# Output projection pipelined over three tiles and all engines, its weights loaded during attention, in an eight-core transformer layer

## The diff under test

- wo is loaded by GpSimd during attention, into `B1all`, which attention doesn't use; the transposed input of the FFN gets a tensor of its own.
- The output bias is no longer added by VectorE: it is split into three bf16 rows in the first block and enters as one more matmul with three rows, once for each 512 columns.
- The work on a tile is spread. VectorE takes the first statistics directly from PSUM, the second ones from the residual tile, and quantises; GpSimd works out scale and shift of both norms and adds the residual; ScalarE applies both norms. Four PSUM banks hold the projection instead of two.
- VectorE's program of one step is the first statistics of tile t, the second ones of t-1 and the quantisation of t-2; TensorE transposes tile t+1 ahead of projecting t, and ScalarE does the first norm of t ahead of the second one of t-1.
- The diagonal matrices are no longer loaded: VectorE makes them at the start of the FFN, 96 operations of 128x128.

```diff
-    boB = alloc("boB", [128, D], F32, side="right")
+    bo3 = alloc("bo3", [3, D], BF16, side="right")
+    ones3 = alloc("ones3", [3, 128], BF16, side="right")
...
-    x3T = B1all.ap().rearrange("p (c t) -> p c t", t=T + 2)
...
-            for i, dst in enumerate((bvB, bvB, boB, boB)):
-                off = (i % 2) * 512
+            for i in range(2):
                 e.wait_ge(bias_mm, i + 1)
-                e.tensor_copy(dst[:, off:off + 512], pbc[i % 2][:, :]).then_inc(bias_out, 1)
+                e.tensor_copy(bvB[:, i * 512:(i + 1) * 512], pbc[i][:, :])
+            for i in range(3):
+                n = dve.inc(e.tensor_copy(bopart[i][:, :], borow[:, :]))
+                e.wait_ge(dve.sem, n)
+                if i < 2:
+                    n = dve.inc(e.tensor_tensor(borow[:, :], borow[:, :], bopart[i][:, :],
+                                                ALU.subtract))
+                    e.wait_ge(dve.sem, n)
+            e.engine_nop().then_inc(bias_out, 1)
...
+    wosb = [B1all[:, c * D:(c + 1) * D] for c in range(NC)]
+    wo_in = sem("wo_in")
...
+        @blk.gpsimd
+        def _(e):
+            for c in range(NC):
+                e.dma_start(out=wosb[c], in_=dw["wo"][c * 128:(c + 1) * 128, :]
+                            ).then_inc(wo_in, 16)
...
+    x3Tall = alloc("x3Tall", [128, NC * (T + 2)], BF16)
+    x3T = x3Tall.ap().rearrange("p (c t) -> p c t", t=T + 2)
...
+    def first_norm(t):
+
+
+        return max(2 * t, 1)
+
+    def second_norm(t):
+        return min(2 * t + 3, 2 * NT)
...
+                    e.wait_ge(x2_norm, t - 2)
...
+            def o_transpose(t):
+                if t >= 1:
+                    e.wait_ge(o_ev, t)
+                for c in range(NC):
+                    ins = e.transpose(ptrO[:, c * 128:(c + 1) * 128],
+                                      B2[t][:, c * 128:(c + 1) * 128], iden[:])
+                ins.then_inc(o_tr, 1)
+
+            def o_project(t):
+                e.wait_ge(o_ev, t + 1)
+                if t >= 2:
+                    e.wait_ge(o_norm, 2 * (t - 1))
+                for ofs in range(2):
+                    out = po4[2 * (t % 2) + ofs][:, :]
+                    for c in range(NC):
+                        e.matmul(out, oT[t % 2][:, c * 128:(c + 1) * 128],
+                                 wosb[c][:, ofs * 512:(ofs + 1) * 512],
+                                 start=(c == 0), stop=False)
+                    ins = e.matmul(out, ones3[:, :], bo3[:, ofs * 512:(ofs + 1) * 512],
+                                   start=False, stop=True)
+                    ins.then_inc(o_mm, 1)
...
+            o_transpose(0)
+            e.wait_ge(wo_in, 16 * NC)
             for t in range(NT):
+                if t + 1 < NT:
+                    o_transpose(t + 1)
+                o_project(t)
+                if t >= 3:
+                    x3_transpose(t - 3)
+            for t in range(NT - 3, NT):
+                x3_transpose(t)
+
+        @blk.scalar
+        def _(e):
+            def o_evict(t):
+                e.wait_ge(o_tr, t + 1)
                 if t >= 2:
...
+                    e.wait_ge(o_mm, 2 * (t - 1))
+                e.copy(oT[t % 2][:, :], ptrO[:, :]).then_inc(o_ev, 1)
+
+            def norm1(t):
+                e.wait_ge(ln_ab, first_norm(t))
+                if t >= 1:
+                    e.wait_ge(x2_done, t)
                 for ofs in range(2):
...
+                    e.activation(out=an[:, ofs * 512:(ofs + 1) * 512],
+                                 in_=po4[2 * (t % 2) + ofs][:, :], func=AF.Identity,
+                                 bias=lag[t % 2][:, 4:5], scale=lag[t % 2][:, 3:4]
+                                 ).then_inc(o_norm, 1)
+
+            def norm2(t):
+                e.wait_ge(ln_ab, second_norm(t))
+                if t >= 2:
+                    e.wait_ge(x3q_done, t - 1)
+                e.activation(out=x3f[t % 2][:, :], in_=xre[t % 3][:, :], func=AF.Identity,
+                             bias=lag[2 + t % 2][:, 4:5], scale=lag[2 + t % 2][:, 3:4]
+                             ).then_inc(x2_norm, 1)
...
+            o_evict(0)
             for t in range(NT):
-                e.wait_ge(o_tr, t + 1)
+                if t + 1 < NT:
+                    o_evict(t + 1)
+                norm1(t)
+                if t >= 1:
+                    norm2(t - 1)
+                if t >= 3:
+                    x3_evict(t - 3)
+            norm2(NT - 1)
+            for t in range(NT - 3, NT):
+                x3_evict(t)
+
+        @blk.gpsimd
+        def _(e):
+            def coeffs(i):
+                a = lag[i]
+                pool.inc(e.tensor_scalar(out=a[:, 2:3], in0=a[:, 1:2], scalar1=1.0, scalar2=EPS,
+                                         op0=ALU.mult, op1=ALU.add))
+                e.wait_ge(pool.sem, pool.n)
+                pool.inc(e.tensor_tensor(a[:, 3:4], a[:, 2:3], mhalf[:, :], ALU.pow))
+                e.wait_ge(pool.sem, pool.n)
+                e.tensor_scalar(out=a[:, 4:5], in0=a[:, 0:1], scalar1=a[:, 3:4], scalar2=-1.0,
+                                op0=ALU.mult, op1=ALU.mult).then_inc(ln_ab, 1)
+
+            def store_x2(t):
+                e.wait_ge(x2_done, t + 1)
+                e.dma_start(out=dx2[t * 128:(t + 1) * 128, :], in_=xre[t % 3][:, :]
+                            ).then_inc(x2_out[t % 3], 16)
+
+            for t in range(NT):
+                e.wait_ge(ln_var, first_norm(t))
+                coeffs(t % 2)
+                if t >= 1:
+                    e.wait_ge(ln_var, second_norm(t - 1))
+                    coeffs(2 + (t - 1) % 2)
+                e.wait_ge(xre_in[t % 3], 16 * (t // 3 + 1))
+                e.wait_ge(o_norm, 2 * t + 2)
+                e.tensor_tensor(xre[t % 3][:, :], an[:, :], xre[t % 3][:, :], ALU.add
+                                ).then_inc(x2_done, 1)
+                store_x2(t)
+            e.wait_ge(ln_var, second_norm(NT - 1))
+            coeffs(2 + (NT - 1) % 2)
+            for i in range(3):
+                e.wait_ge(x2_out[i], 16 * ((NT - i + 2) // 3))
+
+        @blk.vector
+        def _(e):
+            def stats(src0, src1, i, free_at):
+                dve.inc(e.bn_stats(lst[i][:, 0:6], src0))
+                n = dve.inc(e.bn_stats(lst[i][:, 6:12], src1))
+                if free_at:
+                    e.wait_ge(*free_at)
+                e.wait_ge(dve.sem, n)
+                e.bn_aggr(lag[i][:, 0:2], lst[i][:, :]).then_inc(ln_var, 1)
+
+            def stats1(t):
+                e.wait_ge(o_mm, 2 * t + 2)
                 if t >= 2:
...
+                    e.wait_ge(ln_var, first_norm(t - 2))
+                stats(po4[2 * (t % 2)][:, :], po4[2 * (t % 2) + 1][:, :], t % 2,
+                      (o_norm, 2 * (t - 1)) if t >= 2 else None)
+
+            def stats2(t):
+                e.wait_ge(x2_done, t + 1)
+                if t >= 2:
+                    e.wait_ge(ln_var, second_norm(t - 2))
+                stats(xre[t % 3][:, 0:512], xre[t % 3][:, 512:1024], 2 + t % 2,
+                      (x2_norm, t - 1) if t >= 2 else None)
+
+            def quant(t):
+                e.wait_ge(x2_norm, t + 1)
+                n = dve.inc(e.reduce_max(sxc[:, 0:1], x3f[t % 2][:, :], axis=AXX,
+                                         apply_absolute_value=True))
+                e.wait_ge(dve.sem, n)
+                n = dve.inc(e.tensor_scalar(out=sxc[:, 1:2], in0=sxc[:, 0:1], scalar1=1e-5,
+                                            scalar2=1.0 / 127.0, op0=ALU.max, op1=ALU.mult))
+                e.wait_ge(dve.sem, n)
+                n = dve.inc(e.reciprocal(sxc[:, 2:3], sxc[:, 1:2]))
+                e.wait_ge(dve.sem, n)
+                n = dve.inc(e.tensor_scalar(out=q16[:, :], in0=x3f[t % 2][:, :],
+                                            scalar1=sxc[:, 2:3], scalar2=None, op0=ALU.mult))
+                if t >= 2:
+                    e.wait_ge(x3_tr, t - 1)
+                e.wait_ge(dve.sem, n)
+                e.tensor_scalar(out=x3q[t % 2][:, :], in0=q16[:, :], scalar1=sxc[:, 1:2],
+                                scalar2=None, op0=ALU.mult).then_inc(x3q_done, 1)
 
             e.memset(x3T[:, :, 0:1], 0.0)
             e.memset(x3T[:, :, T + 1:T + 2], 0.0)
             for t in range(NT):
...
+                stats1(t)
+                if t >= 1:
+                    stats2(t - 1)
                 if t >= 2:
...
+                    quant(t - 2)
+            stats2(NT - 1)
+            quant(NT - 2)
+            quant(NT - 1)
...
+    diag = alloc("diag", [128, 3 * HCH * 128], BF16)
+    diag_made = sem("diag_made")
     Ab = [alloc(f"Ab_{i}", [128, 258], BF16) for i in range(NAB)]
     H2 = alloc("H2", [128, (HCH + 1) * 256], F32)
-    H2q = [alloc(f"H2q_{i}", [128, HCH * 256], BF16) for i in range(2)]
+    H2q = [B1all[:, i * HCH * 256:(i + 1) * HCH * 256] for i in range(2)]
...
+                if s == 0:
+                    e.wait_ge(diag_made, c + 1)
...
```

(140 more changed lines are left out.)

## The computation

```python
x = x + layernorm(attention(layernorm(x)))       # 16 heads, window of 128, then @ wo + bo
x = x + layernorm(ffn(layernorm(x)))
# per core: x is 2048 x 1024, hidden width 4096
def bit_linear(x, w):     # x quantised to 8 bits per row, w to -1, 0, 1
    ...
def ffn(x):
    h = bit_linear(x, w1)
    h = depthwise_conv1d(h) + conv_b             # 3 taps along the sequence
    return bit_linear(silu(h), w2)
```

## Baseline

| What | Value |
|---|---|
| Time, median of 3 runs | 1391.74 us (1386.59 to 1391.9) |
| Profiled execution: time, span of its slowest core | 1386.7 us, 1385.2 us |
| Spans of the eight cores | 1366.1 to 1385.2 us |
| TensorE, VectorE, ScalarE, GpSimd busy over the span | 71%, 53%, 36%, 6% |
| In 600 to 640 us: VectorE, TensorE, ScalarE busy | 30.06, 19.03, 7.27 of 40 us |
| Granted clock in 600 to 640 us, in 500 to 520 us | 0.74, 0.91 |
| DMA share in 600 to 640 us, in 480 to 500 us | 0.31, 0.86 |
| First matmul of the projection waits for wo | 27.1 us |
| In attention, VectorE's line 534 waits for the w1 stores, for the w2 stores | 25.8 us, 13.3 us |
| 128x512 statistics, aggregation (VectorE) | 0.69 us, 0.21 us |
| Quantisation: 128x1024 maximum, scaling to int16, scaling to bf16 (VectorE) | 1.22, 0.75, 0.49 us |
| Eviction of a transposed 128x1024 tile (ScalarE) | 0.99 to 1.03 us |
| One small GpSimd operation of the norm's coefficients | 0.19 to 0.55 us |

### Its profile

How to read it: one execution, slowest core, us unless ns; L and a number is a source line. 1 busy time by engine, 2 the same in 40 slices (tenths; PEclk the granted TensorE clock), 3 DMA queues, 4 the chain that set the end, 5 groups by cost and what they waited for, 6 DMA issues and landing times. The chain is left out here.

```text
span 1385.2 us, 20747 instructions; the slowest of 8 cores (1366.1 to 1385.2 us)
## 1 busy us (share of the span) xinstructions
PE 979.6 (71%) x6546; PEld 600.4 (43%) x6546; DVE 731.9 (53%) x1084; ACT 493.7 (36%) x971; POOL 89.3 (6%) x167
## 2 busy tenths in 40 slices
PE   3209999900578882354434397999999999999986
PEld 1204444400344551121212285757575757575742
DVE  4623337954466773577777625353636363636360
ACT  1303331000567773111111173626262535353511
POOL 0020100000000001000000000111101010101013
PEclk9999999955677786677776698999999999999998
DMA  3468674055688887823233100000000000000001
GB/s 94 139 147 203 175 191 120 0 163 170 188 229 235 248 264 179 161 80 106 84 107 84 31 2 1 17 31 10 30 9 31 17 24 24 24 24 24 24 23 54
DMA packets 49951, 130.53 MB, mean 94 GB/s; under 512 B 6451, under 2 KB 14900, under 8 KB 49718
## 3 DMA queue, kind: packets, MB, share of 16 engines
q1 hardware_dynamic: 42502, 113.37, 26.8%
q0 software_dynamic: 7344, 15.83, 6.8%
HBM read 119.84 MB, written 20.97 MB: 102 GB/s over the span
## 5 line engine op out<-in xcount | busy, mean ns | idle before, releaser
L829 PE MATMUL pA<-B1all,w1r 128*128 128x258 bf16 x2048 | 269.6, 274 | 1.7 <-PEq L611 1.7
L854 PE MATMUL pM<-w2r,H2q 128*128 128x512 fp8e4 x1024 | 252.0, 381 | 6.6 <-ACT out L924 3.9
L829 PEld LDWEIGHTS pA<-B1all,w1r 128*128 128x128 fp8e4 x2048 | 199.8, 98 | 33.3 <-issue 2.8
L664 PE MATMUL po<-wo,oT 128*128 128x512 bf16 x256 | 85.7, 508 | 144.8 <-ACT oT L684 117.8
L914 ACT ACTIVATE H<-pC,cbs,mwc 128x256 f32<-128x256 f32 x256 | 145.5, 568 | 84.6 <-PE pC L841 84.2
L975 DVE TENSOR_REDUCE amx<-H 128x256 f32<-128x2560 f32 (+1 forms) x24 | 80.9, 3370 | 156.6 <-ACT H L914 155.2
L907 ACT CAST Ab<-pA 128x258 bf16<-128x258 f32 x256 | 96.5, 377 | 186.8 <-PE pA L829 186.1
L340 DVE TENSOR_REDUCE wsum<-wstage 128x1 f32<-128x1024 f32 x64 | 78.0, 1220 | 135.1 <-DMA wstage<-w1t 87.5
L520 ACT ACTIVATE expm<-psc,negC 128x384 bf16<-128x384 f32 (+1 forms) x256 | 127.2, 567 | 48.0 <-PE psc L477 26.2
L854 PEld LDWEIGHTS pM<-w2r,H2q 128*128 128x128 bf16 x1024 | 99.6, 98 | 95.1 <-issue 11.1
L301 PE MATMUL pq<-B1all,wsb 128*128 128x512 bf16 x512 | 113.0, 384 | 27.2 <-DMA wsb<-wq 27.2
(11 more groups left out here) (122 smaller groups left out, 861.3 us busy)
## 6 DMA issues: line engine op xcount, KB each, us to landing
wstage<-w1t SPq DMA_DIRECT2D x64, 512.0 KB, 5.5
wstage<-w2t SPq DMA_DIRECT2D x64, 512.0 KB, 4.3
xin<-x SPq DMA_DIRECT2D x16, 512.0 KB, 3.8
xre<-x SPq DMA_DIRECT2D x16, 512.0 KB, 4.0
out<-out SPq DMA_DIRECT2D x32, 256.0 KB, 2.0
w1tern<-tern SPq DMA_DIRECT2D x32, 128.0 KB, 4.8
w2tern<-tern SPq DMA_DIRECT2D x32, 128.0 KB, 3.9
w1r<-w1tern SPq DMA_DIRECT2D x8, 512.0 KB, 5.0
```

The costliest lines, as they stand in the source:

```text
L664: ins = e.matmul(po4[ofs][:, :], oT[t % 2][:, c * 128:(c + 1) * 128], wosb[c][:, ofs * 512:(ofs + 1) * 512], start=(c == 0), stop=(c == NC ...
L829: ins = e.matmul(pA[n % 2][:, 0:258], w1r[:, d * DH + c * 128:d * DH + (c + 1) * 128], x3T[:, d, s * TS:s * TS + 258], start=(d == 0), sto ...
L854: ins = e.matmul(pM[n % 3][:, :], H2q[sm % 2][:, c * 256 + tsl * 128:c * 256 + tsl * 128 + 128], w2r[:, c * D + ofs * 512:c * D + (ofs + 1 ...
```

## Expected

VectorE's serial chain bound the projection's block, 15.2 us a tile; overlapped, 14 us filling, 120 us for 15 tiles and 11 us tail make 145 against 260 us. 1391.7 - 115 + 12 = 1289, predicted 1290 us, range 1266 to 1320.

## On the chip

New time over old: 0.9313, so faster.

The changed kernel took 1294.48 us (median; 1291.27 to 1298.21), the kernel before in the same comparison 1391.82 us: a ratio of 0.9313, with a 95% interval of 0.9273 to 0.9354. The ratio compares the means of the fast executions; one of the four of the kernel before, at 1419.38 us, was in the slow state and is left out of it. The profiled executions took 1298.2 and 1386.7 us, 88.5 us apart. The FFN has hardly changed; the gain is in the projection's block.

| us | before | after |
|---|---|---|
| from the start to attention | 352.3 | 357.6 |
| attention | 177.2 | 189.4 |
| output projection | 255.5 | 149.8 |
| FFN to the end | 591.8 | 593.4 |

The account below looks back on a forecast made before the run.

Parts of the forecast that it names:

- What it gave back elsewhere: Outside the projection's block: wo's 4 MB cost perhaps 8 us, splitting the bias 2 us, making the diagonals 2 us; 12 in sum.
- The loading of wo: Loading wo during attention removes the first tile's 27.1 us wait, but costs perhaps 8 us where DMA engines are 86% busy.
- Which engine sets the 8 us: Projection, per tile: TensorE 8.5 to 9.3 us at the low clock, VectorE 6.6, GpSimd 5.8, ScalarE about 4.5; taken as 8.
- The small terms: Bias split costs 2 us more in the first block; making diagonals, about 0.4 us per hidden chunk, may cost 2 us.
- The way to the other side: Projection's engine chain stays at 15.2 us a tile, gaining 7 us; wo stretches attention by 20: about 1409 us; slower: 0.02.

## Review

### Why the prediction was right, and where a step was wrong

**The main cause.** The change made the kernel faster (1391.8 to 1294.5 us) because three tiles of the output projection are in work at once on four engines: a tile takes 8.25 us where VectorE's serial chain took 13.7 to 15.2, 14.1 us in the mean (core 5). The work taken off VectorE is not what counts by itself: with the same division of the work among the engines but one tile at a time, a tile took 15.04 us, the block 254.7 us (before: 255.5, of which 27 us was a wait for wo) and the kernel 1397.4 us, no better than before, though VectorE was busy only 30 us of 80. That overlap without the division would not have done is an estimate, and no run shows it: VectorE was busy 60.4 of 80 us before, some 10.6 us a tile.

The forecast of 1290 us met 1294.5 us. It had the block at 14 us to fill the pipeline, 120 us for 15 periods and 11 us of tail, 145 us; core 5 shows 15.7 + 120.0 + 14.0 = 149.8 us. What it gave back elsewhere was put at 12 us, and is 19 us by the medians over the cores (5.3 ahead of attention, 12.2 in attention, 1.6 in the FFN).

**The loading of wo.** The forecast had the first projection's wait of 27 us for wo disappear and attention grow by about 8 us. Both happened, but attention grew more: from 177.2 to 189.4 us. With the load alone put back, attention took 173.9 us, the block grew from 149.8 to 169.4 us, and the kernel took 1304.9 us. So the early load is worth 10 to 17 us of the 97, because attention's DMA engines are busy already: their share was 0.92 while wo was loaded and 0.77 in the same part of attention without it, and VectorE's wait for the w1 stores is 37.8 us with the early load, one wait of 10.8 us among them, and 24.9 us without (25.8 us before the change). The cost of 12 to 15 us is one and a half times to nearly double the forecast.

**Which engine sets the 8 us.** This step was wrong, and that the forecast of 8 us a tile came out is luck, since two errors cancelled. The forecast had TensorE as the slowest engine, 8.5 to 9.3 us a tile at its low clock and less at a higher one, and VectorE at 6.6 us. In fact the granted clock rose from 0.74 to 0.91 (600 to 680 us), with TensorE busy 57.9 us of these 80 and not 36.7. Eight matmuls took 1.89 us (3.51 us in a slow stretch), and TensorE had time to spare: with the add moved, below, it did the same work in a shorter period. VectorE took 8.25 us and not 6.6: its scaling of a tile to int16 took 2.84 instead of 0.75 us, because GpSimd's residual add started just before it, in 13 of the 16 tiles on every core. The hold-up renews itself: the scaling ends only behind the add, and everything up to the next add (the rest of the quantisation, the first statistics, the coefficients, the first norm) follows it with no pause over 0.2 us, and the next scaling starts 0.06 us after the next add. With the add on VectorE the scaling took 0.75 us, the period was 7.3 us although VectorE had 1.22 us more to do, and the kernel took 1276.9 us. The loop from add to add through GpSimd's coefficients is not far below: the first two periods, before VectorE has a tile to quantise, took 6.7 us, and VectorE waited 1.68 us for the add.

The Trainium skill says in "SBUF — State Buffer", under "Who interferes with whom", that VectorE and GpSimd share a pair of ports, that a `tensor_scalar` can run in a mode that needs it, and that whichever of the two is issued first holds it for its whole instruction while the other waits. The trace doesn't name the mode, but it agrees with the rest: the scaling ends 0.55 us after the add (683.29 against 682.74 us), also where it began 0.30 us after it and took 2.60 us (633.75 against 633.20 us), whereas statistics of a PSUM tile that VectorE takes during an add, at 569.22 us, keep their 0.68 us. The Trainium skill also warns in "Perfetto Trace Analysis", under "Optimizing Scalar/DVE Operations", that moving work between VectorE and GpSimd might not help, because they share a port; here the moved add cost 15 to 18 us against leaving it on VectorE, 13.8 us of it in the block.

**The small terms.** The bias split and the diagonals were put at 2 us each. By the medians over the cores the first matmul of Q came 2.2 us later (106.9 against 104.7 us), and the FFN took 1.6 us longer (593.4 against 591.8); the 96 operations that make the diagonals took 15.71 us beside TensorE's work, 0.49 us for each of 32 hidden chunks where the forecast had 0.4. The start of attention came 5.3 us later in all, and 2.4 to 3.5 us later in the four variants, which have the same program up to there; the part beyond 2.2 us lies where the program is unchanged, and its cause wasn't tested.

**The way to the other side.** The forecast named a chain with a semaphore at every step, no faster than before, as the danger. It is real: without the overlap of tiles it has 15.04 us a tile, 1 us more than VectorE's own chain. What keeps it off the path is the order of the programs. With only the two norms of ScalarE swapped a tile took 9.62 us and the kernel 1316.3 us, as the chain from one residual add through the second statistics, coefficients and both norms to the next add then closes, while VectorE idles. I had expected that swap to change nothing: I had left out GpSimd's coefficients of the next tile, which stand in the middle of that chain.

### What to carry to other kernels

Spreading the serial chain over engines gained nothing here until several tiles were in work; count both the busiest engine and the longest loop from one tile to the next, with each engine's program order in it. For an operation of VectorE that moves to GpSimd, look at what VectorE runs at that moment: a 0.75 us scaling grew to 2.84 us beside the add. A load that is moved out of one wait into a stage with busy DMA engines gives back part of what it saves (here some 15 of 20 us by the profiles); compare both stages.

### What the runs showed of the hardware

- VectorE's scaling of 128x1024 f32 to int16 takes 0.75 us, and 2.84 us if it starts just behind GpSimd's 2.35 us add; started 0.30 us behind it, it took 2.60 us. Both times it ended 0.55 us after the add. The other way round, a GpSimd operation of 0.26 us took 0.69 us behind the start of the scaling.
- TensorE's granted clock in 600 to 680 us of the two kernels went from 0.74, with a gap of about 8 us in every tile and 36.68 busy us, to 0.91, with 57.88 busy us.
- Loading wo beside attention's traffic raised the share of the DMA engines from 0.77 to 0.92 over 40 us, and VectorE's longest wait for a store of w1 from 4.0 to 10.8 us.
